# Attention and mixture-of-experts layer on eight cores: a second buffer for the weighted values, and the third projection of a pair of heads four turns earlier

## The chip, the cores and the metric

The kernel runs on the eight NeuronCores of one Trainium2 chip. Every core runs the same program on its own part of the data and none of them waits for another. The time is that of the slowest core, in microseconds (us); the median of three runs counts. A core has five engines that run beside each other and wait for each other by semaphores: PE (TensorE, matmuls), DVE (VectorE), ACT (ScalarE), POOL (GpSimd) and SP (SyncE, which here only issues DMAs). Each works through its instructions strictly in the order in which the program writes them.

## The reference

A transformer layer with the norm behind each of its two parts. First causal attention over 1024 tokens, 16 heads of 64 columns, four batches; then a mixture of 16 experts, of which two per token count, with a shared one beside them. Cut to what matters here:

```python
q = einsum('bse,hde->bhsd', x, Wq) + bq          # k and v likewise
scores = where(causal, -inf, einsum('bhsd,bhtd->bhst', q, k) / scale)
att = softmax(scores) / scale
z = einsum('bhst,bhtd->bhsd', att, v)            # (b, h, s, dh)
z = z.reshape(b, s, h * dh)                      # no transpose: the rows of a head stay together
x = layernorm(x + z @ proj)
x = layernorm(x + ffn(x, ...))                   # top-2 of 16 experts and a shared expert
```

Since `z` is reshaped without a transpose, 16 rows of one head make up the 1024 columns of one row of the matrix that is projected.

## The kernel before

A core has one batch and eight of its heads, as four pairs (`NPAIR`). A pair has eight tiles of 128 queries (`QT`), so there are 32 steps `g` and, with the two heads of a pair, 64 turns (`TURNS`); pair n has the turns 16n to 16n + 15. A loop over the turns is written out for PE, ACT and DVE alike, and tables say at which turn each further piece of work comes: `QK_TURNS` gives the four projections (queries and keys, two halves of the tokens each) of the next pair, as offsets into the pair before it; `OUT_TURN` gives the output projection `project_out(n)` of pair n, at offset 11 of the pair after it; `V_AT` gives the matmuls that weight the values.

One turn, for tile g and head h, runs through the engines like this:

- PE: `transposes` of the probabilities of four turns ago into `ps_t` (L572), then `scores` (L540 where a tile has more than 512 keys, else L518; the mask is added by L503). The scores of tile g wait until the exponentials of tile g - 1 have read the same PSUM bank (`exp_done`). Then `weighted_values` (L592) into `ps_z` and whatever the tables put there, all of it in the one bank `ps_m`: each use of that bank waits until the use before it has been read out (`m_freed`).
- DVE: the second half of the copy of transposed probabilities from `ps_t` to `pt` (L747), the maximum of a score tile (`maxima`, L872), the reciprocal of its row sum, and then for a projection `take_lo` (L856), which takes the low half of the split result and frees `ps_m`.
- ACT: the first half of the copy to `pt` (L745), `exponentials` of the turn before (L770), for a projection `take_hi` (L761), and at the end of a group of two query tiles `take_z` (L783), which copies the weighted values from `ps_z` to `zt`.
- POOL: normalises the probabilities (L340) and splits the weights of the experts in between.
- SP: once the four groups of a pair are in `zt`, four DMAs (L322) carry them into `zs`, in which the rows lie as `project_out` (L604) needs them. Behind them, in the same queue, come the DMAs that swap the heads of the pair after the next.

`zt` has one buffer. So the first group of the next pair, which `take_z` copies at offset 8 of that pair, waits until the four DMAs of the pair before have landed:

```python
    if m == 0:
        at_least(act, z_moved, n * 64)
```

The transposed probabilities are `pt = sb("pt", [P, 2, 2, QT, 2, P])`: partition, head, slot, key tile, query tile of the group, query. Group m of a pair uses slot m % 2 and 2m + 2 key tiles.

Below, border n stands for the turns 16n + 7 to 16n + 13 of pair n, n = 1, 2, 3: there the values of the pair before leave and the new pair's first group comes.

Of the kernel before, what the change touches and what calls it, by code (L numbers as in the profile page):

```python
# [25 lines left out]
P = 128  # L26
BANK = 512
B, S, E = 4, 1024, 128
H, DH = 16, 64
HALVES = CORES // B  # L30
NPAIR = H // 2 // HALVES
T_OUT = NPAIR * P
HCOLS = NPAIR * P
HP = H // 2
QT = S // P
# [19 lines left out]
WGU_STEPS = [STEPS - QT + k for k in (-1, 0, 0, 1, 2, 3, 4, 5, 6)]  # L55
V_TURNS = [0, 1, 2, 3, 4, 5, 5, 6]
WARM_UP = 8
QK_TURNS = [[7, 9, 11, 15]] + [[3, 7, 13, 15]] * (NPAIR - 2)
OUT_TURN = [2 * QT * (n + 1) + 11 for n in range(NPAIR - 1)]
XT_TURN = [min(turn + 6, TURNS - 1) for turn in OUT_TURN]  # L60
GATE_TURN = 2 * QT * (NPAIR - 1) + 3
# [22 lines left out]
for _turn in range(LAST_TURN):  # L84
    _n, _i = divmod(_turn, 2 * QT)
    _at = []
    _at += [("v", t) for t in range(QT) if V_TURNS[t] == _turn]
    if _n + 1 < NPAIR and _i in QK_TURNS[_n]:
        _at += [("qk", _n + 1, QK_TURNS[_n].index(_i))]
    _at += [("out", n) for n in range(NPAIR - 1) if OUT_TURN[n] == _turn]  # L90
# [20 lines left out]
def at_least(engine, semaphore, value):  # L111

    if value > 0:
        engine.wait_ge(semaphore, value)
# [8 lines left out]
def layer(nc, d, out):  # L123
    with ExitStack() as ctx:
        def sb(name, shape, dt=F32):
            return ctx.enter_context(nc.sbuf_tensor(name, shape, dt))
# [4 lines left out]
        def sem(name):  # L131
            return ctx.enter_context(nc.semaphore(name))
# [31 lines left out]
        rowsum = sb("rowsum", [P, 2, RING])  # L164
        rinv = sb("rinv", [P, 2, RING])
        pt = sb("pt", [P, 2, 2, QT, 2, P])
        zt = sb("zt", [P, S])
        zs = sb("zs", [P, HP, 2, DH])
        ident = sb("ident", [P, P])
        hide = sb("hide", [P, 2, 2, P], BF16)  # L170
# [61 lines left out]
        pv_done, z_done, z_moved = sem("pv_done"), sem("z_done"), sem("z_moved")  # L232
# [43 lines left out]
        with nc.Block() as block:  # L276
            @block.sync
            def _(sp):

                sp.dma_start(wqk_raw[:, :, 0:P], d["w_qk"][:, :, 0:P]).then_inc(w0_in, 16)  # L280
                sp.dma_start(xraw[:, BANK:S], d["xT"][:, BANK:S]).then_inc(x_in1, 16)
                sp.dma_start(wv_raw[:, :], d["w_v"]).then_inc(wv_in, 16)
                sp.dma_start(bv[:, :], d["b_v"]).then_inc(bv_in, 16)
                sp.dma_start(wqk_raw[:, :, P:HCOLS], d["w_qk"][:, :, P:HCOLS]).then_inc(wqk_in, 16)
                sp.dma_start(pw[:, :, :], d["proj"]).then_inc(pw_in, 16)
                sp.dma_start(x_tok[:, :, :], d["x_tok"].rearrange("(n p) e -> p n e", p=P)).then_inc(late_in, 16)
                sp.dma_start(gw[:, :], d["gate_w"]).then_inc(late_in, 16)
                sp.dma_start(wd[:, 0:ROUTED, :], d["w_down"]).then_inc(late_in, 16)
                sp.dma_start(wd[:, ROUTED, :], d["ws_down"]).then_inc(late_in, 16)

                def swap_heads(n, chunk):

                    if n > 1:
                        sp.wait_ge(scores_done, 2 * QT * (n - 1))
                    sp.wait_ge(m_freed, M_OF["qk", n, 2 * chunk + 1] + 1)
                    cols = slice(chunk * BANK, (chunk + 1) * BANK)
                    kinds = slice(1 - chunk, 2)
                    for h in range(2):
                        own, other = slice(h * DH, (h + 1) * DH), slice((1 - h) * DH, (2 - h) * DH)
                        sp.dma_start(kq[other, n % 2, :, kinds, cols].bitcast(F32),  # L300
                                     qk[own, n % 2, :, kinds, cols].bitcast(F32)).then_inc(swapped, 16)

                swap_heads(0, 0)
                swap_heads(0, 1)

                sp.wait_ge(wv_split, 1)
                sp.wait_ge(wqk_split, 1)
                sp.wait_ge(lo_split, 4)
                for i in range(2):
                    sp.dma_start(wgu_raw[:, i, 0:ROUTED, :], d["w_gate_up"][i]).then_inc(wgu_in, 16)  # L310
                    sp.dma_start(wgu_raw[:, i, ROUTED, :], d["ws_gate_up"][i]).then_inc(wgu_in, 16)
                swap_heads(1, 0)
                swap_heads(1, 1)
                for n in range(NPAIR):


                    sp.wait_ge(z_done, (n + 1) * MT)
                    if n > 0:
                        sp.wait_ge(m_filled, M_OF["out", n - 1] + 1)
                    for head in range(2):  # L320
                        for odd in range(2):
                            sp.dma_start(zs[odd * DH:(odd + 1) * DH, :, head, :],  # L322
                                         zt[head * DH:(head + 1) * DH, odd * BANK:(odd + 1) * BANK]
                                         .rearrange("p (q r) -> p q r", r=DH)).then_inc(z_moved, 16)
                    if n + 2 < NPAIR:
                        swap_heads(n + 2, 0)
                        swap_heads(n + 2, 1)
                for t in range(NPAIR):
                    sp.wait_ge(ob_done, t + 1)
                    sp.dma_start(out[t * P:(t + 1) * P, :], ob[:, t, :]).then_inc(stored, 16)  # L330
                sp.wait_ge(stored, NPAIR * 16)
# [418 lines left out]
            def _(act):  # L750
# [23 lines left out]
                def take_z(gm):  # L774

                    n, m = divmod(gm, MT)
                    act.wait_ge(pv_done, gm + 1)
                    if m == 0:
                        at_least(act, z_moved, n * 64)
                    rows = 2 * P // H  # L780
                    dst = zt[:, :].rearrange("p (o q i) -> p o q i", o=2, q=HP)[:, :, :, m * rows:(m + 1) * rows]
                    src = ps_z[:, 0:2 * P].rearrange("p (i q o) -> p o q i", q=HP, o=2)
                    nc.scalar.copy(dst, src).then_inc(z_done, 1)  # L783

# [32 lines left out]
                for turn in range(LAST_TURN):  # L817
                    if turn >= T_LAG:
                        copy_probs(act, True, *divmod(turn - T_LAG, 2))
                    if 0 < turn <= TURNS:  # L820
                        exponentials(*divmod(turn - 1, 2))
                    for use in M_AT[turn]:
                        if use[0] == "qk":
                            take_hi(*use[1:])
                        elif use[0] == "xT":
                            rows_hi(*use[1:])
                        elif use[0] == "wT":
                            take_weights(*use[1:])
                    if turn == GATE_TURN + 2:
                        gate_exp(0)  # L830
                    for gm, part in V_AT.get(turn, ()):
                        if part == V_PARTS[gm % MT] - 1:
                            take_z(gm)
                    if turn in FFN_TURNS:
                        silu(FFN_TURNS.index(turn))
                take_z(GROUPS - 1)
                for k in range(len(FFN_TURNS), NT):
                    silu(k)
# [237 lines left out]
def build_program(shapes):  # L1076
    nc = bass.Bass("TRN2", target_bir_lowering=False)
    inputs = {name: nc.dram_tensor(name, shape, F32, kind="ExternalInput").ap() for name, shape in shapes.items()}
    out = nc.dram_tensor("out", (T_OUT, E), F32, kind="ExternalOutput").ap()
    layer(nc, inputs, out)  # L1080
    return nc
# [39 lines left out]
```

## Time and profile before

| | |
|---|---|
| three runs | 199.15, 211.51, 197.43 us; median 199.15 |
| profiled execution | 198.94 us, of which 197.4 us are the span from the first to the last instruction of the slowest core |
| cores | 190.3 to 197.4 us |
| PE busy on the slowest core | 168.3 us, 85% of the span |
| DVE, ACT, POOL busy | 122.1, 102.0, 82.7 us |
| chain that ended last | PE 64%, issue 9%, DVE 9%, ACT 7%, DMA 5% |

The busy times are sums over stages that have different limits. PE's clock is granted by the chip and changes while the kernel runs; the profile shows the clock as a share of full speed, 1.00 at 2.4 GHz and 0.50 at 1.2 GHz, and a mean of these over a stretch in which both occur. The rest of the time of the profiled execution, 1.54 us, lies around the span.

### The profile page before, as it was taken

Reading aid. Unit: us, or ns where it says so; the run is one execution under the profiler, and the core shown is the slowest. Engines: PE = TensorE matmul, PEld = TensorE weight load, DVE = VectorE, ACT = ScalarE, POOL = GpSimd, SP = SyncE. Lnnn points to the kernel's source line nnn. Section 1 sums busy time; section 2 is a strip of 40 time slices with the busy share of each in tenths; the row PEclk is TensorE's granted clock in tenths of the full one; section 3 lists DMA queues with packets and bytes.
Section 4 is the critical chain, followed back from the end, with each engine's and each line's share of the span. In section 5 each row is a group of like instructions: output and inputs, shape, how many; then the busy total and the mean of one; then the engine's idle time right before and its main releaser. Section 6 shows DMA issues by size and latency. Waiting matters only on the chain.

```text
span 197.4 us, 5359 instructions; the slowest of 8 cores (190.3 to 197.4 us)
## 1 busy us (share of the span) xinstructions
PE 168.3 (85%) x1668; PEld 124.1 (63%) x1668; DVE 122.1 (62%) x316; ACT 102.0 (52%) x244; POOL 82.7 (42%) x126
## 2 busy tenths in 40 slices
PE   6399888999994998999499899974997899988780
PEld 2275556667674865765388567554864679988670
DVE  0359967877654478674554787654697325636773
ACT  0554468785554258665442776544576623425300
POOL 7396324445523343522231548976679100010032
PEclk9969999999996699999958999997899999999999
DMA  5799931205435000170520005330000003000000
GB/s 131 189 290 207 219 130 42 70 3 115 100 84 132 0 3 0 38 178 3 144 75 0 0 3 125 90 88 22 5 0 0 3 3 96 12 0 3 0 28 27
DMA packets 15322, 13.12 MB, mean 66 GB/s; under 512 B 9280, under 2 KB 11200, under 8 KB 15296
## 3 DMA queue, kind: packets, MB, share of 16 engines
q1 hardware_dynamic: 15008, 12.53, 25.9%
q10 hardware_dynamic: 288, 0.27, 0.5%
q8 instruction: 14, 0.23, 0.5%
q14 instruction: 12, 0.10, 0.2%
HBM read 4.14 MB, written 0.26 MB: 22 GB/s over the span
## 4 chain that ended last, share of the span: by engine, by line
PE 64%; issue 9%; DVE 9%; ACT 7%; DMA 5%; SPq 2%; POOL 2%; DVEq 0%; POOLq 0%; ACTq 0%
PE ps_z L592 16%; PE ps_t L572 10%; PE ps_s L540 9%; PE ps_m L460 6%; PE ps_s L518 5%; PE ps_m L604 5%; PE ps_s L460 5%; ACT probs L770 3%; DMA zs<-zt 3%; DMA raw<-xT 2%; SPq L322 2%; PE ps_s L503 2%; DVE pt L747 1%; PE ps_z L460 1%; DVE negmax L872 1%
## 5 line engine op out<-in xcount | busy, mean ns | idle before, releaser
L340 POOL TENSOR_SCALAR probs<-probs,rinv 128x128 f32<-128x128 f32 (+7 forms) x64 | 47.7, 746 | 68.1 <-DVE rinv L878 67.9
L872 DVE TENSOR_REDUCE negmax<-ps_s 128x1 f32<-128x128 f32 (+7 forms) x64 | 48.2, 753 | 19.6 <-PE ps_s L503 19.5
L770 ACT ACTIVATE probs<-ps_s,negmax 128x128 f32<-128x128 f32 (+7 forms) x64 | 47.7, 746 | 4.2 <-DVE negmax L872 3.6
L745 ACT COPY pt<-ps_t 128x384 f32<-128x384 f32 (+5 forms) x48 | 23.1, 480 | 32.0 <-PE ps_t L572 31.7
L592 PE MATMUL ps_z<-pt,v 128*64 128x256 f32 (+1 forms) x320 | 38.4, 368 | 1.2 <-DVE pt L747 1.2
L540 PE MATMUL ps_s<-qk 64*128 64x320 f32 (+3 forms) x96 | 29.4, 417 | 8.6 <-ACT probs L770 8.6
L747 DVE COPY pt<-ps_t 128x384 f32<-128x384 f32 (+5 forms) x48 | 26.5, 551 | 15.2 <-PE ps_t L572 15.2
L572 PEld LDWEIGHTS ps_t<-ident,probs 64*128 64x128 f32 x576 | 25.1, 145 | 12.3 <-issue 11.2
L572 PE MATMUL ps_t<-ident,probs 64*128 64x64 f32 x576 | 30.2, 236 | 2.2 <-DVE pt L747 1.2
L540 PE MATMUL ps_s<-kq 64*128 64x320 f32 (+3 forms) x96 | 29.2, 415 | 1.3 <-ACT probs L770 1.3
L592 PEld LDWEIGHTS ps_z<-pt,v 128*64 128x64 f32 x320 | 20.7, 136 | 10.9 <-issue 2.7
L540 PEld LDWEIGHTS ps_s<-qk 64*128 64x128 f32 x96 | 17.3, 212 | 10.2 <-issue 10.0
L540 PEld LDWEIGHTS ps_s<-kq 64*128 64x128 f32 x96 | 17.3, 212 | 2.1 <-issue 1.7
L427 POOL TENSOR_TENSOR veps<-mv,epst 128x1 f32<-128x1 f32 x8 | 1.5, 190 | 36.8 <-DVE mv L890 18.7
L460 PE MATMUL ps_s<-xn,split 128*128 128x256 f32 x108 | 15.4, 289 | 1.7 <-ACT probs L770 1.1
L460 PE MATMUL ps_m<-split 128*128 128x512 f32 x48 | 15.2, 425 | 1.5 <-DVE qk L856 0.7
L460 PEld LDWEIGHTS ps_s<-xn,split 128*128 128x128 f32 x108 | 13.6, 189 | 2.6 <-issue 2.5
L783 ACT COPY zt<-ps_z 128x256 f32<-128x256 f32 x16 | 5.9, 371 | 17.7 <-PE ps_z L592 10.2
L878 DVE RECIPROCAL rinv<-rowsum 128x1 f32<-128x1 f32 x64 | 10.0, 157 | 7.9 <-ACT probs L770 7.3
L503 PE MATMUL ps_s<-hide 64*128 64x128 bf16 (+1 forms) x128 | 13.9, 214 | 0.0
L518 PE MATMUL ps_s<-qk 64*128 64x128 f32 (+3 forms) x96 | 13.3, 346 | 0.1
L770 ACT ACTIVATION_READ_ACCUMULATOR probs<-ps_s,negmax 128x1 f32 x64 | 13.0, 202 | 0.0
(124 smaller groups left out, 207.3 us busy)
## 6 DMA issues: line engine op xcount, KB each, us to landing
kq<-qk SPq DMA_DIRECT2D x8, 512.0 KB, 6.4
kq<-qk SPq DMA_DIRECT2D x8, 256.0 KB, 3.8
zs<-zt SPq DMA_DIRECT2D x16, 128.0 KB, 2.4
raw<-w_gate_up SPq DMA_DIRECT2D x2, 512.0 KB, 5.4
pw<-proj SPq DMA_DIRECT2D x1, 512.0 KB, 9.2
wd<-w_down SPq DMA_DIRECT2D x1, 512.0 KB, 7.9
raw<-w_qk SPq DMA_DIRECT2D x1, 384.0 KB, 8.5
raw<-xT ACTq DMA_DIRECT2D x1, 256.0 KB, 3.4
```

Of the source, the lines that this page charges most:

```text
L340: nc.gpsimd.tensor_scalar(row, row, rinv[:, h, g % RING:g % RING + 1], SCALE, ALU.mult, ALU.mult).then_inc(probs_done, 1)
L460: last = nc.tensor.matmul(bank, a[x], b[y], start=i == 0, stop=i == 2 and not open_end)
L503: last = nc.tensor.matmul(tile[:, first:P], hide[rows, version, 0, :], hide[rows, version, 1, first:P], start=False, stop=version == 1)
L518: nc.tensor.matmul(score_tile(g, h), x[rows[h], 0, qt * P:(qt + 1) * P], y[rows[h], 1, 0:w], start=i == 0, stop=False)
L540: nc.tensor.matmul(score_tile(g, h)[:, keys[s]], source[s][rows[s], x, 0, qt * P:(qt + 1) * P], source[s][rows[s], y, 1, keys[s]], start=i ...
L572: last = nc.tensor.transpose(ps_t[:, half, at:at + DH], probs[rows, head, g % RING, kt * P:(kt + 1) * P], ident[rows, rows])
L592: last = nc.tensor.matmul(ps_z[h * DH:(h + 1) * DH, i0 * P:2 * P], v[:, kt, cols], pt[:, h, gm % 2, kt, i0:2, :].rearrange("p i q -> p (i ...
L745: nc.scalar.copy(dst, src).then_inc(evac_act, 1)
L747: nc.vector.tensor_copy(dst, src).then_inc(evac_dve, 1)
L770: nc.scalar.activation(probs[:, h, g % RING, 0:w], score_tile(g, h), ACT.Exp, bias=negmax[:, h, g % RING:g % RING + 1], accum_out=rowsum[: ...
L872: nc.vector.tensor_reduce(negmax[:, h, g % RING:g % RING + 1], score_tile(g, h), AX.X, ALU.max, negate=True).then_inc(max_done, 1)
L878: nc.vector.reciprocal(rinv[:, h, g % RING:g % RING + 1], rowsum[:, h, g % RING:g % RING + 1]).then_inc(rinv_done, 1)
```

## The change

Two things. `zt` becomes a list of two buffers, used by even and odd pairs. The first is the old one, written as two rows of 512; the second lies in columns of `pt` that nothing uses: slot 0, key tiles 6 and 7 of both heads (slot 0 holds the groups m = 0 and 2, with at most six key tiles). `take_z` then waits for the DMAs of the pair before the last, not of the last. And the third projection of the pairs 2 and 3 moves from offset 13 to offset 9 of the pair before, ahead of that pair's `project_out` in the order of the bank `ps_m`.

```diff
-QK_TURNS = [[7, 9, 11, 15]] + [[3, 7, 13, 15]] * (NPAIR - 2)
+QK_TURNS = [[7, 9, 11, 15]] + [[3, 7, 9, 15]] * (NPAIR - 2)
...
-        zt = sb("zt", [P, S])
+        zt = [sb("zt", [P, 2, BANK]), pt[:, :, 0, QT - 2:QT].rearrange("p h k i q -> p h (k i q)")]
...
                             sp.dma_start(zs[odd * DH:(odd + 1) * DH, :, head, :],
-                                         zt[head * DH:(head + 1) * DH, odd * BANK:(odd + 1) * BANK]
+                                         zt[n % 2][head * DH:(head + 1) * DH, odd]
                                          .rearrange("p (q r) -> p q r", r=DH)).then_inc(z_moved, 16)
...
                     if m == 0:
-                        at_least(act, z_moved, n * 64)
+                        at_least(act, z_moved, (n - 1) * 64)
                     rows = 2 * P // H
-                    dst = zt[:, :].rearrange("p (o q i) -> p o q i", o=2, q=HP)[:, :, :, m * rows:(m + 1) * rows]
+                    dst = zt[n % 2][:, :, :].rearrange("p o (q i) -> p o q i", q=HP)[:, :, :, m * rows:(m + 1) * rows]
```

On PE, at border 1 (and alike at border 2), the difference of the two orders where the projection now stands, behind the scores of the second head of query tile 4 (320 columns) and ahead of those of tile 5 (384):

```order
 L503 MATMUL ps_s<-hide 128x64
 L503 MATMUL ps_s<-hide 128x128
+L460 MATMUL ps_m<-split 128x512 x3
 L540 MATMUL ps_s<-qk 128x384
 L540 MATMUL ps_s<-kq 128x384
```

The three matmuls of the projection came 39 rows later before; now they stand at turn 25, ahead of the scores of turn 26 and of `project_out` at turn 27.

On PE, where they stood, at turn 29:

```order
 L592 MATMUL ps_z<-pt,v 64x256 x2
 L592 MATMUL ps_z<-pt,v 64x128 x2
-L460 MATMUL ps_m<-split 128x512 x3
 L572 MATMUL ps_t<-ident,probs 128x64 x12
 L540 MATMUL ps_s<-qk 128x512
```

Behind the weighted values the transposes of turn 30 now follow at once.

On ACT, border 1, the order before, from the exponential of turn 23 to those of tile 5, with the semaphores waited for:

```order
L770 ACTIVATE probs,rowsum<-ps_s,negmax 128x512 [waits max_done,t_done]
L783 COPY zt<-ps_z 128x16x16 [waits pv_done,z_moved]
L745 COPY pt<-ps_t 128x2x3x64 [waits t_done,pv_done]
L770 ACTIVATE probs,rowsum<-ps_s,negmax 128x640 [waits max_done,t_done] x2
L745 COPY pt<-ps_t 128x2x4x64 [waits t_done,pv_done]
```

And the same place now:

```order
L770 ACTIVATE probs,rowsum<-ps_s,negmax 128x512 [waits max_done,t_done]
L783 COPY pt<-ps_z 128x2x8x16 [waits pv_done]
L745 COPY pt<-ps_t 128x2x3x64 [waits t_done,pv_done]
L770 ACTIVATE probs,rowsum<-ps_s,negmax 128x640 [waits max_done,t_done]
L761 ACTIVATE qk<-ps_m,bqs 128x512 [waits m_filled,scores_done,swapped]
L770 ACTIVATE probs,rowsum<-ps_s,negmax 128x640 [waits max_done,t_done]
```

The wait for `z_moved` is gone from the copy of the weighted values, and the projection's `take_hi` stands between the two exponentials of tile 4. On DVE its `take_lo` moves likewise, from behind the first maximum of tile 7 to behind the first of tile 5. POOL's order is the same, and on SP only the source of two of the four sets of DMAs differs.

## Rows read from the trace of the kernel before

**Rows 1.** Span and mean granted clock of the slowest and fastest core
```profile
core 0: 197.4 us, clock 0.948
...
core 7: 190.3 us, clock 0.990
```

**Rows 2.** Core 0, waits: engine, line, releaser; sum us, times, longest us
```profile
PE ps_s L540 <- ACT probs L770: 9.9, 7, 3.0
...
ACT zt L783 <- DMA zs<-zt: 7.3, 3, 2.6
```

**Rows 3.** Core 0, the chain that ended last, border 1: start us, us, what
```profile
57.76 2.42 DMA zs<-zt
```

**Rows 4.** Core 0, ACT's timeline, border 1: start, us, work [idle before <-releaser]
```profile
60.26 0.37 ACT L783 COPY zt<-ps_z 128x256 f32<-128x256 f32 x1 [2.22 <-DMA zs<-zt]
...
60.89 0.81 ACT L770 ACTIVATE probs<-ps_s,negmax 128x640 f32<-128x640 f32 x1
...
73.84 0.69 ACT L761 ACTIVATE qk<-ps_m,bqs 128x512 fp32r<-128x512 f32 x1 [1.09 <-PE ps_m L460]
```

**Rows 5.** Core 0, PE's timeline, border 1, its end, and border 3
```profile
58.95 0.26 PE L503 MATMUL ps_s<-hide 64*128 64x64 bf16 x2
61.94 0.66 PE L540 MATMUL ps_s<-qk 64*128 64x384 f32 x1 [2.74 <-ACT probs L770]
...
65.49 2.99 PE L604 MATMUL ps_m<-pw,zs 128*128 128x128 f32 x16
...
72.67 0.97 PE L460 MATMUL ps_m<-split 128*128 128x512 f32 x3
...
76.31 0.46 PE L540 MATMUL ps_s<-kq 64*128 64x512 f32 x1 [0.30 <-ACT probs L770]
...
130.44 0.87 PE L592 MATMUL ps_z<-pt,v 128*64 128x256 f32 x8 [0.96 <-DVE pt L747]
...
135.87 0.66 PE L540 MATMUL ps_s<-qk 64*128 64x384 f32 x1 [2.85 <-ACT probs L770]
```

**Rows 6.** Core 0, DVE's timeline, borders 1 and 3
```profile
58.18 0.83 DVE L872 TENSOR_REDUCE negmax<-ps_s 128x1 f32<-128x640 f32 x1 [1.12 <-PE ps_s L503]
...
58.99 0.73 DVE L856 SCALAR_TENSOR_TENSOR qk<-ps_m,bqk,qk 128x512 fp32r<-128x512 f32 x1
...
60.10 0.81 DVE L872 TENSOR_REDUCE negmax<-ps_s 128x1 f32<-128x640 f32 x1
...
72.33 1.08 DVE L872 TENSOR_REDUCE negmax<-ps_s 128x1 f32<-128x896 f32 x1
...
132.16 0.82 DVE L872 TENSOR_REDUCE negmax<-ps_s 128x1 f32<-128x640 f32 x1 [1.11 <-PE ps_s L503]
...
133.53 0.81 DVE L872 TENSOR_REDUCE negmax<-ps_s 128x1 f32<-128x640 f32 x1
```

**Rows 7.** Core 2, PE's timeline, border 3
```profile
134.59 0.41 PE L540 MATMUL ps_s<-qk 64*128 64x384 f32 x1 [2.85 <-ACT probs L770]
...
135.65 0.41 PE L540 MATMUL ps_s<-kq 64*128 64x384 f32 x1
...
136.59 2.05 PE L604 MATMUL ps_m<-pw,zs 128*128 128x128 f32 x16
```

**Rows 8.** Core 0 by stage: us, busy (count) PE, PEld, DVE, ACT, POOL; granted clock, DMA, GB/s
```profile
0.00:16.00 16.00, 10.96 (x46) 6.31 (x46) 6.38 (x13) 5.82 (x11) 10.69 (x23) 0.89 0.76 203
...
43.00:60.00 17.00, 16.20 (x191) 10.77 (x187) 10.59 (x28) 9.70 (x28) 8.30 (x13) 1.00 0.41 95
60.00:80.00 20.00, 17.29 (x171) 13.14 (x173) 13.04 (x27) 11.99 (x26) 7.00 (x11) 0.83 0.11 27
...
97.00:117.00 20.00, 17.22 (x169) 13.18 (x171) 12.54 (x25) 11.70 (x26) 6.30 (x9) 0.83 0.11 27
117.00:134.00 17.00, 14.98 (x190) 10.32 (x186) 11.19 (x34) 8.99 (x27) 14.06 (x21) 1.00 0.41 95
134.00:154.00 20.00, 16.42 (x185) 12.45 (x187) 12.88 (x40) 12.51 (x27) 14.52 (x18) 0.91 0.01 2
```

## The prediction

> **What bounds the kernel now.** I read the spans of the cores first, then who waits for whom, then the chain that ended last, and last the timelines around the waits. The slowest core takes 197.4 us and the fastest 190.3, with the same program; what differs is the granted clock, 0.948 against 0.990 [rows 1]. So two things cost time: work, and clock that isn't granted. From these two cores I price the second. Core 0 lost 0.052 × 197.4 = 10.3 us of clock, core 7 lost 0.010 × 190.3 = 1.9; the difference of 8.4 us of lost clock goes with 7.1 us of span, so a lost microsecond costs 0.85 us.
>
> Who waits: PE, the engine on most of the chain, waits 9.9 us for exponentials, and ACT waits 7.3 us, three times, for the DMAs that empty `zt` [rows 2]. The timelines tie the two together: at border 1 the last DMA lands at 57.76 + 2.42 = 60.18 [rows 3], `take_z` starts at 60.26 after 2.22 us of idle time, and the exponential of tile 4, queued behind it, starts at 60.89 [rows 4]. PE has ended at 59.21 and starts the scores of tile 5 at 61.94, 2.74 us late; at border 3 it is 2.85 [rows 5]. And behind such a stop the clock falls: the mean is 1.00 in the stage 43 to 60 us and 0.83, 0.83 and 0.91 in the three stages that begin with a border [rows 8], which is 3.4 + 3.4 + 1.8 = 8.6 us of lost clock on core 0. The other loss, 0.11 × 16 = 1.8 us, is at the start, where nothing changes.
>
> **The removed wait.** `take_z` of pairs 1, 2 and 3 no longer waits for the last DMAs. What comes last then? At border 1 the maximum of tile 4's first head, done at 58.18 + 0.83 = 59.01 [rows 6]. DVE didn't wait for ACT here, so its times stand. The exponential can then start at about 59.05, 1.84 us earlier. From the start of that exponential to the scores that wait for it the trace has 61.94 - 60.89 = 1.05 us [rows 4, 5], so PE could go on at 60.10: its stop shrinks from 2.74 to 0.9 us. `take_z` (0.37 us) and the copy behind it fit before 59.01.
>
> **The moved projection.** It adds and removes nothing in number: three matmuls, one `take_hi`, one `take_lo`, no DMA; SP's swap for that half waits for the fourth projection, which stays. It now fills PE's stop. It needs `ps_m`, which the second projection's `take_lo` frees at 58.99 + 0.73 = 59.72 [rows 6]; with 0.9 us of matmuls (0.97 less the overlap at the end) [rows 5] PE is through at 60.67, so the scores of tile 5's first head start there and not at 60.10: 1.27 us earlier than now instead of 1.84. `take_hi` runs from 60.72 for 0.69 us, and queued behind it on ACT is the second exponential of tile 4, whose maximum is ready at 60.10 + 0.81 = 60.91 [rows 4, 6]; it starts at 61.35 and PE's second scores of tile 5 at 62.40. From there to the end of `project_out` core 2 shows what it takes at full clock: 0.94 us of scores and 2.05 of `project_out` [rows 7], that is, until 65.39. The DMAs that it needs landed at 60.18, over 3 us before. `take_lo` of the moved projection frees `ps_m` at about 63.2, just before `project_out` wants it at 63.3; 0.1 us of slack, and the copy queued behind that `take_lo` on DVE has 1.5 us until the next transposes want it.
>
> Before, at full clock, the same end would be 61.94 + (136.59 - 134.59) + 2.05 = 65.99 [rows 5, 7]. So up to there a border gains only 0.6 us at full clock: the projection takes 0.57 of the 1.84, and its `take_hi` holds up the second exponential. It is given back at turn 29, where the projection is gone: at least the 0.9 us of PE. At most 1.35: the scores at 76.31, which wait for an exponential [rows 5], had ACT busy with `take_hi` from 73.84 [rows 4] while the maximum was ready at 72.33 + 1.08 = 73.41 [rows 6]; with two copies first that exponential comes at 73.8 and the scores at 74.95. Between 0.9 and 1.35 I take 1.2, as the row shows ACT to be the later one. Border 2 has the same work, and its stage reads like that of border 1, PE 17.22 against 17.29 us busy and 0.83 both times [rows 8]: 0.6 + 1.2 = 1.8 us each.
>
> Border 3 has no projection. Its maxima are done at 132.98 and 134.34 [rows 6]; the exponentials follow at once, and the scores at 134.08 and 135.44. Before, the first was at 135.87 [rows 5], the second at full clock 1.06 later [rows 7], at 136.93. Gain 1.5 us. PE still stops there for 1.1 us.
>
> **The sum at full clock** is 1.8 + 1.8 + 1.5 = 5.1 us.
>
> **The clock.** Does it still fall when the stop is short? At border 1 PE would stop for 0.57 and 0.35 us with work between. The trace of before has a stop of 0.96 us at 130.44 [rows 5], and the stage in which it lies, 117 to 134 us, has 1.00 [rows 8]. So I take it that the clock stays up at borders 1 and 2, and at border 3 too, where 1.1 us is nearest to that row and far from 2.74. The 8.6 us of lost clock then come back at 0.85: 7.3 us. All or nothing of it are the two ends.
>
> Together 5.1 + 7.3 = 12.4, and 197.4 - 12.4 = 185.0 us of span for core 0. From the other side: core 7 without its lost clock would take 190.3 - 1.9 × 0.85 = 188.7, less 5.1 is 183.6, and a core that loses clock at the start as core 0 does has 1.5 more, 185.1. The profiled execution has 198.94 - 197.4 = 1.54 us around the span: 186.5 us. The slowest of eight may lose a little more at the start, so I say **187.0 us**. The median of the runs, 199.15, is 0.2 above the profiled execution; I leave that aside, as 2% (4 us) is about what a measurement of this kernel can tell from no change.
>
> **Rivals.**
> - *The clock falls all the same.* For: it fell after each of the three stops on core 0, and I don't know how short a stop must be. Against: the 0.96 us row. Then only the 5.1 us stay: 193.8 us. With one or two borders recovered, 189 to 191.
> - *The wait is handed on.* `take_hi` and `take_lo` of the moved projection now stand ahead of the exponential and the copy that PE wants at the border. If they come as late as the whole of their length, 0.69 + 0.73 us [rows 4, 6] at borders 1 and 2, and the clock falls too, the gain is 5.1 - 2.8 = 2.3 and the time 196.6: no change. Against it: the maxima come later than ACT needs, by the rows above.
> - *Denser matmuls lower the clock* (slower). If PE, with its stops closed, were granted throughout what it has in the stage 60 to 80, 0.83 [rows 8], from 43 us to the end of the experts' first half at 176 us, 121 us after the change, it would lose 0.17 × 121 × 0.85 = 17.5 us against the forecast: 204 us. It turns slower than before once 14.6 us of clock are lost. Against: the densest stage, 43 to 60 us with PE busy for 16.20 of 17, has 1.00 [rows 8], while the other seven cores run the same program.
>   The Trainium skill ("TensorE: Matmul & The Clock Gate", Part 1, its caveats) says that a current limit takes a die to 13/16 of the clock once three of its cores run dense matmuls; as an estimate from that figure it would be 0.1875 × 121 × 0.85 = 19 us, some 206 us. By that rule, the stage 43 to 60 should show it already, and the trace doesn't agree: 1.00 on the slowest core.
> - *It doesn't do what it says*, because the copy into `pt` waits for something else. The order shows only `pv_done` on it; I give this nothing.
>
> **How the numbers follow.** Forecast, 185 to 188.5: 0.62. The clock falls at some or all borders, 188.5 to 194: 0.24. Handed on, about 196.6: 0.09. Denser, 204: 0.05. The low end is the forecast with 1.35 for 1.2 twice and without the loss at the start, 186.5 - 0.3 - 1.5 = 184.7; the high end takes in the whole of the second case, 193.8. That leaves 0.14 above and a little below: 184.7 to 193.8. Faster by over 2% (under 195.0) is 0.62 + 0.24 = 0.86; within 2% 0.10 (the handed-on case and a mild form of the last one); slower by over 2% 0.04.
>
> **What the profile of the changed kernel would show.** Right: no wait of ACT for `zs<-zt` or its like; at the borders 1 and 2 the projection directly behind the scores with 320 columns, PE's stops under 0.7 us; at border 3 one of about 1.1; granted clock 1.00 in every stage behind 16 us; `project_out` of all three pairs at about 2.05 us, and no longer 2.99. Cores closer together than 7.1 us. Wrong: a clock under 0.9 in a stage with a border, PE waiting for exponentials over 1.5 us there, or `project_out` waiting for `ps_m` or for the DMAs.

## The result, and the profile after

| | before | after |
|---|---|---|
| median of the runs | 199.87 us (4 runs) | 187.86 us (4 runs) |
| profiled execution, span of the slowest core | 198.94, 197.4 | 187.78, 186.2 |
| spans of the cores | 190.3 to 197.4 | 184.7 to 186.2 |

The ratio is 0.9502, 95% interval 0.936 to 0.9644. Here and below the medians are those of all runs, while the ratios leave out executions in which some cores ran at a lower granted clock throughout.

Span and mean granted clock of the fastest and the slowest core after; the 7.1 us between them [rows 1] have become 1.5:

```profile
core 1: 184.7 us, clock 1.000
...
core 6: 186.2 us, clock 0.984
```

Core 6, waits (engine, line, releaser; sum us, times, longest us):

```profile
POOL probs L340 <- DVE rinv L878: 57.7, 49, 2.4
...
PE ps_s L540 <- ACT probs L770: 3.7, 7, 1.1
```

Against [rows 2], PE's wait for exponentials has gone from 9.9 to 3.7 us, its longest from 3.0 to 1.1, and ACT's wait for `zs<-zt` is no longer in the view. The largest wait of all, POOL's 57.7 us, is not what sets the time: PE has 67% of the chain that ended last, and POOL 2%. The page's chain by engine:

```profile
PE 67%; DVE 10%; issue 10%; ACT 6%; DMA 3%; POOL 2%; DVEq 1%; POOLq 0%; SPq 0%; ACTq 0%
```

Core 6 by stage (us, busy time and count of each engine, granted clock, DMA share, GB/s): the start, then a stage from each border on:

```profile
0.00:16.00 16.00, 10.65 (x42) 6.28 (x42) 5.91 (x12) 5.49 (x10) 10.91 (x23) 0.89 0.76 201
60.00:77.00 17.00, 15.38 (x175) 11.08 (x177) 13.18 (x28) 11.45 (x24) 8.08 (x12) 1.00 0.14 34
94.00:111.00 17.00, 16.00 (x193) 11.50 (x192) 13.03 (x29) 12.02 (x25) 7.86 (x10) 1.00 0.13 33
128.00:145.00 17.00, 14.76 (x173) 10.44 (x169) 12.04 (x38) 11.77 (x24) 12.53 (x16) 1.00 0.01 2
```

The 0.83, 0.83 and 0.91 of [rows 8] are 1.00; the 0.89 at the start is still there. PE at border 1, the end of that border, and border 3:

```profile
57.63 0.41 PE L540 MATMUL ps_s<-qk 64*128 64x320 f32 x1
...
59.31 0.26 PE L503 MATMUL ps_s<-hide 64*128 64x64 bf16 x2
...
60.23 0.93 PE L460 MATMUL ps_m<-split 128*128 128x512 f32 x3 [0.66 <-DVE qk L856]
61.09 0.44 PE L540 MATMUL ps_s<-qk 64*128 64x384 f32 x1
...
63.25 0.41 PE L540 MATMUL ps_s<-kq 64*128 64x384 f32 x1 [0.77 <-ACT probs L770]
...
64.42 2.02 PE L604 MATMUL ps_m<-pw,zs 128*128 128x128 f32 x16 [0.28 <-issue]
...
73.53 0.39 PE L540 MATMUL ps_s<-kq 64*128 64x512 f32 x1
...
126.07 0.41 PE L540 MATMUL ps_s<-qk 64*128 64x384 f32 x1 [1.14 <-ACT probs L770]
...
128.25 2.05 PE L604 MATMUL ps_m<-pw,zs 128*128 128x128 f32 x16
```

The stop of 2.74 us [rows 5] has become one of 0.66, in which PE waits for `ps_m`, and one of 0.77; that of 2.85 one of 1.14. `project_out` takes 2.02 us where it took 2.99.

**Where the time came from.** A measure that needs no clock average is the distance on PE from the first scores with 320 columns (offset 8 of the pair, as at 57.63) to the last scores with 512 columns (offset 15, as at 73.53), at each border:

| kernel | border 1 | border 2 | border 3 | sum |
|---|---|---|---|---|
| before, core 0 (clock fallen at all three) | 19.58 | 20.10 | 17.35 | 57.0 |
| before, at full clock | 17.07 | 17.12 | 15.85 | 50.0 |
| after, all cores | 15.90 | 15.52 | 14.33 | 45.75 |

The line "at full clock" is from the cores of before whose clock stayed up (core 7 at border 2, cores 2 and 3 at border 3), and from run e3 below for border 1. The slowest cores differ by 197.4 - 186.2 = 11.2 us, and the borders by 57.0 - 45.75 = 11.25: the gain lies wholly there. 57.0 - 50.0 = 7.0 of it are clock and 50.0 - 45.75 = 4.3 are waits and work. On the cores of before a border with one low stretch of the clock was 1.3 to 1.6 us longer, with two 2.5 to 3.

### The profile page after: what moved, and what is told of

Its sections match the earlier page's. It is cut to its first block, busy times and chain, and to the rows that moved or that the text cites. A ratio compares the mean times of both kernels' runs of the same rounds, so it can differ in the third digit from the quotient of the medians.

```text
span 186.2 us, 5358 instructions; the slowest of 8 cores (184.7 to 186.2 us)
## 1 busy us (share of the span) xinstructions
PE 162.0 (87%) x1668; PEld 118.4 (64%) x1668; DVE 121.0 (65%) x316; ACT 102.8 (55%) x244; POOL 82.8 (44%) x126
## 4 chain that ended last, share of the span: by engine, by line
PE 67%; DVE 10%; issue 10%; ACT 6%; DMA 3%; POOL 2%; DVEq 1%; POOLq 0%; SPq 0%; ACTq 0%
PE ps_z L592 18%; PE ps_t L572 10%; PE ps_s L540 8%; PE ps_m L460 7%; PE ps_s L518 5%; PE ps_s L460 5%; PE ps_m L604 4%; ACT probs L770 4%; DMA raw<-xT 3%; DVE qk L856 2%; PE ps_s L503 2%; DVE pt L747 1%; PE ps_z L460 1%; POOL rstd L430 1%; PE ps_t L678 1%
## 5 line engine op out<-in xcount | busy, mean ns | idle before, releaser
L340 POOL TENSOR_SCALAR probs<-probs,rinv 128x128 f32<-128x128 f32 (+7 forms) x64 | 47.6, 746 | 57.9 <-DVE rinv L878 57.7
L572 PEld LDWEIGHTS ps_t<-ident,probs 64*128 64x128 f32 x576 | 23.5, 139 | 10.8 <-issue 9.7
L572 PE MATMUL ps_t<-ident,probs 64*128 64x64 f32 x576 | 28.7, 229 | 1.4 <-DVE pt L747 1.2
L540 PE MATMUL ps_s<-kq 64*128 64x320 f32 (+3 forms) x96 | 26.0, 376 | 2.6 <-ACT probs L770 2.5
L540 PE MATMUL ps_s<-qk 64*128 64x320 f32 (+3 forms) x96 | 26.3, 380 | 1.1 <-ACT probs L770 1.1
L540 PEld LDWEIGHTS ps_s<-kq 64*128 64x128 f32 x96 | 15.1, 186 | 3.6 <-issue 3.2
L540 PEld LDWEIGHTS ps_s<-qk 64*128 64x128 f32 x96 | 15.1, 186 | 3.2 <-issue 3.0
L503 PE MATMUL ps_s<-hide 64*128 64x128 bf16 (+1 forms) x128 | 13.3, 208 | 0.0
L518 PEld LDWEIGHTS ps_s<-qk 64*128 64x128 f32 x96 | 8.6, 186 | 4.3 <-issue 3.9
```

The source lines that it names most:

```text
L340: nc.gpsimd.tensor_scalar(row, row, rinv[:, h, g % RING:g % RING + 1], SCALE, ALU.mult, ALU.mult).then_inc(probs_done, 1)
L503: last = nc.tensor.matmul(tile[:, first:P], hide[rows, version, 0, :], hide[rows, version, 1, first:P], start=False, stop=version == 1)
L518: nc.tensor.matmul(score_tile(g, h), x[rows[h], 0, qt * P:(qt + 1) * P], y[rows[h], 1, 0:w], start=i == 0, stop=False)
L540: nc.tensor.matmul(score_tile(g, h)[:, keys[s]], source[s][rows[s], x, 0, qt * P:(qt + 1) * P], source[s][rows[s], y, 1, keys[s]], start=i ...
L572: last = nc.tensor.transpose(ps_t[:, half, at:at + DH], probs[rows, head, g % RING, kt * P:(kt + 1) * P], ident[rows, rows])
```

## The experiments

**The parts by themselves.** Theory: the buffer closes the stops, and the clock follows. Rival: the clock falls anyway, or the moved projection is what counts.

e1, the change without the projection's move:

```diff
-QK_TURNS = [[7, 9, 11, 15]] + [[3, 7, 9, 15]] * (NPAIR - 2)
+QK_TURNS = [[7, 9, 11, 15]] + [[3, 7, 13, 15]] * (NPAIR - 2)
```

> The second buffer alone; the third projection stays at offset 13. Theory (the removed wait carries the gain, and PE's stops of about 1 us don't cost clock): at borders 1 and 2 PE stops 0.9 us at the scores of tile 5 instead of 2.74, the end of project_out comes 1.0 us earlier at full clock, at border 3 1.5 us; 3.5 us of work and 7.3 us of lost clock, so about 188 us, within 1 us of the changed kernel, granted clock 1.00 in all stages with a border. Rival (the projection in the stop is what holds the clock up): stages with borders 1 and 2 below 0.9, 193 to 195 us. Rival (the projection carries much of the gain): 190 us or more with the clock at 1.00.

Measured: 190.34 us, ratio 0.957 (0.9516 to 0.9623). The borders take 16.36, 16.08 and 14.33 at full clock, but two cores at border 1 (17.9) and two at border 2 (17.63) lost the clock. Core 0 is one of them; its PE at border 1, then that stage:

```profile
59.37 0.41 PE L540 MATMUL ps_s<-qk 64*128 64x384 f32 x1 [0.98 <-ACT probs L770]
...
61.57 0.65 PE L540 MATMUL ps_s<-kq 64*128 64x384 f32 x1 [0.81 <-ACT probs L770]
```

```profile
58.00:66.00 8.00, 6.21 (x57) 5.27 (x55) 5.02 (x11) 3.40 (x8) 3.63 (x6) 0.79 0.37 92
```

Two stops under 1 us, with 1.4 us of work between, can be enough; at border 2 the second stop is 0.52 us, and two of eight cores lost the clock there too. Here the second stop is followed by matmuls of 0.65 us where 0.41 is full clock.

e2, the kernel before with only that line changed to offset 9:

> The third projection at offset 9 alone; one buffer as before. Theory: ACT still waits for the DMAs at all three borders, about 7 us in sum; take_hi now delays the second exponential of tile 4 by 0.7 us, the place where it stood gives 1.2 us back, so about 0.8 us each at borders 1 and 2. PE's stop at borders 1 and 2 is cut into about 0.6 and 1.3 us with the projection between; if that holds the clock there, 191 to 192 us; if the clock falls all the same, 197 us. Border 3 stays as before in both cases. Rival (the projection is worth nothing or harms without the buffer): 199 us or more.

Measured: 194.65 us, ratio 0.9815 (0.9772 to 0.9858), so a gain, but not clearly one of 2%. ACT still waits three times for the DMAs, 7.1 us in all on the slowest core. Core 0, PE at borders 1 and 3, then the two stages:

```profile
58.86 0.94 PE L460 MATMUL ps_m<-split 128*128 128x512 f32 x3 [0.66 <-DVE qk L856]
...
60.95 0.41 PE L540 MATMUL ps_s<-qk 64*128 64x384 f32 x1 [1.15 <-ACT probs L770]
...
128.90 0.66 PE L540 MATMUL ps_s<-qk 64*128 64x384 f32 x1 [2.92 <-ACT probs L770]
```

```profile
60.00:77.00 17.00, 14.92 (x184) 11.05 (x184) 11.87 (x26) 12.28 (x26) 7.33 (x9) 1.00 0.13 32
126.00:145.00 19.00, 15.51 (x161) 12.06 (x163) 13.56 (x41) 10.77 (x25) 12.46 (x17) 0.82 0.04 10
```

The projection splits the stop, and the clock held on 13 of 16 borders 1 and 2 (16.8 to 17.0 us each), with the wait still there. At border 3, which has no projection, the stop stayed and six of eight cores lost the clock.

**The clock alone.** e3: the kernel before, with nine matmuls of zeros into the free bank `ps_m` in each stop; their results are not used, and every wait stays.

```diff
+FILL_TURNS = [2 * QT * (n + 1) + 9 for n in range(NPAIR - 1)]
...
+                def fill(n):
+                    pe.wait_ge(m_freed, M_OF["out", n])
+                    for i in range(9):
+                        nc.tensor.matmul(ps_m[:, :], zeros[:, 0:P], zeros[:, :], start=True, stop=True)
...
                         scores(turn)
+                    if turn in FILL_TURNS:
+                        fill(FILL_TURNS.index(turn))
```

> The kernel before, with nine matmuls of zeros (128 x 512, bf16) into the bank of the projections in PE's stop at each border, some 2 us; they add work and change no result, and ACT's wait for the DMAs stays as it is. Theory (the stop costs its own time and, apart from that, 8.6 us of lost clock at 0.85): ACT still waits 7 us for the DMAs, the scores of tile 5 start where they started, the clock is 1.00 in the stages with a border, and the time falls by up to 7 us to about 192 us. Rival (the lost clock is an accompaniment that costs little, and the gain of the change is the shorter chain of waits): 198 to 200 us.

Measured: 192.58 us, ratio 0.9739 (0.9669 to 0.9809): a gain, though the interval just reaches past 2%; by the medians 6.2 us less than before's 198.78. Core 5, a wait, PE at border 1 and the stages:

```profile
ACT zt L791 <- DMA zs<-zt: 7.1, 3, 2.5
```

```profile
57.91 0.41 PE L546 MATMUL ps_s<-qk 64*128 64x320 f32 x1
...
60.52 2.10 PE L472 MATMUL ps_m<-zeros 128*128 128x512 bf16 x9 [0.66 <-DVE qk L864]
62.57 0.42 PE L546 MATMUL ps_s<-qk 64*128 64x384 f32 x1
...
64.56 2.05 PE L610 MATMUL ps_m<-pw,zs 128*128 128x128 f32 x16
```

```profile
60.00:78.00 18.00, 16.72 (x180) 11.65 (x182) 13.47 (x28) 11.95 (x26) 7.52 (x12) 1.00 0.14 35
94.00:113.00 19.00, 17.48 (x188) 11.84 (x186) 14.00 (x29) 12.45 (x26) 7.73 (x10) 1.00 0.15 37
130.00:148.00 18.00, 15.52 (x189) 11.36 (x189) 12.45 (x39) 12.28 (x26) 13.78 (x18) 1.00 0.01 2
```

ACT waits as long as before, and about half of the whole gain is there: with matmuls of zeros in PE's stops the clock was 1.00 at all 24 borders. That the clock followed the stops, and what it cost, is shown by this.

f4: e1 with three such matmuls at borders 1 and 2, so filling without the projection. f1 is the changed kernel again, on the same chip.

> The second buffer alone, with the projection where it was (offset 13), and three matmuls of zeros at borders 1 and 2 where the change puts the projection. Theory (with the buffer alone the clock fell at 4 of 16 borders because PE stopped there twice, 0.98 and 0.8 or 0.5 us; what fills the first stop holds the clock): no border with a fallen clock, distances 16.36 and 16.08 us at borders 1 and 2 on all cores, and 188.5 to 189.5 us. Rival (the clock there hangs on chance and not on the filling): again about a quarter of the borders at 17.6 to 17.9 us, 190.3 us.

> The changed kernel once more, on the same chip as the three that follow, so that these can be compared with it: about 187.9 us, ratio to the kernel before about 0.95. The distance on PE from the first scores of tile 4 to the last of tile 7 (turns 24 to 31) at borders 1, 2, 3: 15.90, 15.52, 14.33 us on all cores, if the clock stays at 1.00 there.

Measured: f4 188.89 us, 0.9504 (0.9473 to 0.9536); f1 188.15, 0.9439 (0.9396 to 0.9482). In f4 the borders are those of e1 at full clock, 16.36, 16.08 and 14.33, now on every core; core 0, the stage that read 0.79 in e1:

```profile
58.00:66.00 8.00, 6.74 (x78) 5.28 (x77) 5.55 (x13) 4.46 (x10) 3.63 (x6) 1.00 0.36 89
```

So the moved projection does two things. It holds the clock, which e1 lost at 4 of 16 borders 1 and 2. And it shortens border 1 by 16.36 - 15.90 = 0.46 and border 2 by 16.08 - 15.52 = 0.56, about 1.0 us.

**What is left at border 1.** f3 lets `take_hi` of the moved projection wait behind tile 4's second exponential. In ACT's loop:

```diff
+                    for use in M_AT.get(turn - 1, ()):
+                        if use[0] == "qk" and use[1] > 1 and use[2] == 2:
+                            take_hi(*use[1:])
...
-                        if use[0] == "qk":
+                        if use[0] == "qk" and use[1] > 1 and use[2] == 2:
+                            continue
+                        elif use[0] == "qk":
```

> The changed kernel with one thing turned round on ACT: take_hi of the moved projection comes behind the second exponential of tile 4, not ahead of it; the matmuls stay at offset 9. Theory (PE's 0.77 us stop ahead of the second scores of tile 5 is the price of that take_hi): this stop goes, but project_out then waits for take_lo, which DVE cannot start before it has taken the maximum of tile 5, so only 0.1 to 0.4 us of border 1 and 2 is won, 187.2 to 187.8 us. Rival (the whole 0.7 us per border is won): 186.4 us.

Measured: 187.81 us, 0.9446 (0.9417 to 0.9474), no different from f1. Core 0, PE, border 1:

```profile
58.95 0.93 PE L460 MATMUL ps_m<-split 128*128 128x512 f32 x3 [0.67 <-DVE qk L861]
...
61.46 0.41 PE L540 MATMUL ps_s<-kq 64*128 64x384 f32 x1 [0.25 <-ACT probs L770]
...
63.11 2.02 PE L604 MATMUL ps_m<-pw,zs 128*128 128x128 f32 x16 [0.76 <-DVE qk L861]
```

The stop of 0.77 is 0.25, and 0.76 us stand ahead of `project_out`, which waits until `take_lo` has freed `ps_m`. The border gained 0.04 us: once the exponential is early, the bank sets the end.

f2 puts the projection one turn later (`[[3, 7, 10, 15]]`).

> The changed kernel with the third projection one turn later, at offset 10: on PE behind the first scores of tile 5, on ACT its take_hi behind the second exponential of tile 4, on DVE its take_lo behind the second maximum of tile 5. Theory (what the projection is worth hangs on its take_lo being through before project_out wants the bank): PE stops 0.9 us ahead of the first scores of tile 5 and then waits for that take_lo ahead of project_out by 1 us or more; borders 1 and 2 get 0.3 to 1 us longer each, 188.5 to 190 us. Rival (take_hi ahead of the second exponential is what costs, so one turn later is better): borders 1 and 2 shorter by up to 0.5 us, 187 us.

Measured: 194.64 us, 0.9733 (0.97 to 0.9766). Core 0, PE, then DVE:

```profile
59.31 0.41 PE L540 MATMUL ps_s<-qk 64*128 64x384 f32 x1 [0.97 <-ACT probs L770]
...
64.69 2.02 PE L604 MATMUL ps_m<-pw,zs 128*128 128x128 f32 x16 [2.27 <-DVE qk L856]
```

```profile
62.53 0.95 DVE L872 TENSOR_REDUCE negmax<-ps_s 128x1 f32<-128x768 f32 x1
63.57 0.75 DVE L856 SCALAR_TENSOR_TENSOR qk<-ps_m,bqs,qk 128x512 fp32r<-128x512 f32 x1
```

`take_lo` stands behind a maximum of 0.95 us, `project_out` waits for it for 2.27, and the clock fell at 11 of 16 borders 1 and 2. Even where it held, they took 17.40 and 17.55, more than before. This is the *handed on* rival, the fallen clock included, one turn away from the place chosen.

e5 moves the first pair's `project_out` out of the way, to offset 13, and the transpose behind it with it:

```diff
-OUT_TURN = [2 * QT * (n + 1) + 11 for n in range(NPAIR - 1)]
+OUT_TURN = [2 * QT * (n + 1) + (13 if n == 0 else 11) for n in range(NPAIR - 1)]
-XT_TURN = [min(turn + 6, TURNS - 1) for turn in OUT_TURN]
+XT_TURN = [min(turn + (8 if turn % (2 * QT) == 13 else 6), TURNS - 1) for turn in OUT_TURN]
```

> The changed kernel with project_out of pair 0 (border 1 only) two turns later, at offset 13, and the transpose behind it at offset 21; borders 2 and 3 as in the changed kernel. Theory (at borders 1 and 2 of the changed kernel project_out waits for the take_lo of the moved projection, which DVE reaches late; 64.42 us against 64.08 us for the end of the mask, some 0.5 us, and ACT and DVE stand idle meanwhile): border 1 gets shorter than border 2 by 0.4 to 1 us, the whole by as much, about 187.2 us. Rival (the chain over the exponentials sets the pace there anyway): no difference between the borders, 187.8 us.

Measured: 190.46 us, 0.9617 (0.9567 to 0.9667). The theory fell: border 1 took 16.32 instead of 15.90, the stretch from it to border 2 18.05 instead of 17.1, and three cores lost the clock at border 1, behind stops of 0.66, 0.77 and 0.66 us.

**The start.** PE multiplies zeros there eight times (`WARM_UP`) and then, on core 6, waits 3.48 us for data:

```profile
1.88 3.57 PE L466 MATMUL ps_z<-zeros 128*128 128x512 bf16 x8 [1.88 <-DVE zeros L998]
8.93 1.53 PE L476 MATMUL ps_s<-split 128*128 128x512 f32 x4 [3.48 <-DVE split L1003]
```

g1 makes it 16, to take that stop away; g0 is the changed kernel on the same chip.

> The changed kernel with 16 matmuls of zeros at its start and not 8. What is left of lost clock lies at the start: PE stops there for 2 to 3.5 us behind these matmuls until the first tokens are split, and on some cores the clock then falls for one stretch, which costs 1.5 us at a border. Theory (filling that stop holds the clock there too): they end at about 7.2 us instead of 5.45, no core below 0.98 in the first 16 us, the slowest core 0.5 to 1.5 us faster, 186.7 to 187.5 us. Rival (the slowest core is late at the start for its inputs, not for its clock): the clock is mended and the time is as before, 188 us.

> The changed kernel again, to compare the next one with on the same chip: about 188 us, two to four cores with a granted clock of 0.89 in the first 16 us, no border with a fallen clock.

Measured: g1 201.56 us (201.23 to 202.9), g0 188.75, 0.9483 (0.9428 to 0.9538). g1 met neither expectation. The profiled execution, core 0, PE's start, and two stages:

```profile
1.88 5.78 PE L466 MATMUL ps_z<-zeros 128*128 128x512 bf16 x16 [1.88 <-DVE zeros L998]
7.86 1.17 PE L476 MATMUL ps_s<-split 128*128 128x512 f32 x4 [0.20 <-ACT split L813]
```

```profile
0.00:12.00 12.00, 9.02 (x32) 4.48 (x34) 4.13 (x9) 5.37 (x9) 7.26 (x22) 1.00 0.75 200
60.00:150.00 90.00, 84.39 (x892) 59.32 (x890) 59.28 (x150) 54.44 (x130) 45.63 (x64) 0.81 0.23 54
```

The start has its clock, and then 0.81 is granted from about 12 us to between 171 and 179, on all eight cores; in the other five runs four or six cores had a mean of about 0.85. Two runs ask what sets this off: h1, 16 matmuls in the kernel before, and h2, 12 in the changed one.

> The kernel before, with its long stops at the borders, and 16 matmuls of zeros at its start. With 16 of them the changed kernel ran at a granted clock of 0.81 from 12 us to 160 us on all cores. Theory (the unbroken work at the start, on all cores at once, sets this off; the borders have no part in it): 0.81 here too on most cores from about 12 us on, and some 208 to 212 us. Rival (it takes the denser borders of the changed kernel): clock as in the kernel before, 197 to 199 us.

> The changed kernel with 12 matmuls of zeros at its start, half way between 8 and 16; they end at about 6.5 us and leave PE a stop of 1 to 2.5 us. Theory (the unbroken work at the start sets off the clock of 0.81): with a stop left, most cores stay at 1.00 and the slowest core gains some of the 1.5 us that a fallen clock at the start costs, 187 to 187.8 us. Rival (any more work at the start sets it off): 0.81 again and 201 us.

Measured: h1 208.97 us (200.86 to 210.12), with cores at 0.82 to 0.85 in four of its five runs. h2 200.96 (187.15 to 201.08); in two of its six runs no core fell, and they took 187.15 and 188.11, ratio 0.9446 (0.9353 to 0.954), like the changed kernel. h1, core 2, from the start to the first border:

```profile
12.00:60.00 48.00, 46.00 (x424) 30.58 (x426) 33.13 (x75) 27.23 (x71) 21.46 (x27) 0.81 0.44 104
```

h2, cores of one die:

```profile
core 0: 199.4 us, clock 0.847
core 1: 199.1 us, clock 0.845
core 2: 184.8 us, clock 0.999
```

It comes with the kernel before too, ahead of the first border. So the closed stops are not needed for it. Nor is a denser start: with eight matmuls at the start, cores of the changed kernel fell to 0.82 to 0.85 in 4 of 16 runs (two as f1, two as g0; they took 200.45 to 203.46 us). With 12 it was 4 of 6, with 16 all 6: a denser start makes it frequent. Whether the closed stops make it more frequent is not settled; the kernel before took over 208 us in 3 of 44 runs.

## Why the prediction was right or wrong, point by point

- *What bounds the kernel: work and clock that isn't granted.* Shown: e3 gives back the clock alone, and the borders of the changed kernel the rest.
- *The clock, 7.3 us.* Measured 7.0 on core 0. The size was right, the reason too weak, and so the size in part luck. One stop of 0.96 us with 1.00 around it was taken to say that short stops are safe. At border 3 a single one of 1.14 us lost nothing on eight cores, but e1's pairs, 0.98 with 0.81 at border 1 and with 0.52 at border 2, lost it at 4 of 16 borders. What made borders 1 and 2 safe was something in the first stop, the projection (48 of 48 borders in the profiles of after, f1 and g0) or zeros (f4), as long as no third stop follows (e5). The prediction let the projection shorten the stops, but by its reason e1 would have been safe too. Not every run of the changed kernel kept its clock: in the one of 190.17 us a core had 0.966 and took 188.6; where it fell isn't shown.
- *The work, 1.8 + 1.8 + 1.5 = 5.1 us.* Measured 1.17 + 1.60 + 1.52 = 4.3. Border 3 was met, its stop 1.14 for 1.1. **Border 1 is the step that failed**, by 0.6, and the term in it that failed is the 0.6 us up to the end of `project_out`. From the scores with 320 columns to that end it takes 64.42 + 2.02 - 57.63 = 8.81 us now, and at full clock before, in e3, 64.56 + 2.05 - 57.91 = 8.70: nothing is gained there. (At border 2 it is 8.43 on core 6 against 8.75 on core 7 of before, 0.3 gained.) The give-back where the projection stood, forecast as 1.2, was 1.28 at either border. The second scores of tile 5 and `project_out` were to start 62.40 - 59.21 = 3.19 and 63.34 - 59.21 = 4.13 us after the end of the scores of tile 4. They start 63.25 - 59.57 = 3.68 and 64.42 - 59.57 = 4.85 after it. What came in between is in core 6's ACT and DVE:

```profile
61.64 0.69 ACT L761 ACTIVATE qk<-ps_m,bqs 128x512 fp32r<-128x512 f32 x1 [1.24 <-PE ps_m L460]
62.23 0.79 ACT L770 ACTIVATE probs<-ps_s,negmax 128x640 f32<-128x640 f32 x1
```

```profile
62.09 0.96 DVE L872 TENSOR_REDUCE negmax<-ps_s 128x1 f32<-128x768 f32 x1 [0.74 <-PE ps_s L503]
63.21 0.16 DVE L878 RECIPROCAL rinv<-rowsum 128x1 f32<-128x1 f32 x1 [0.16 <-ACT probs L770]
63.31 0.75 DVE L856 SCALAR_TENSOR_TENSOR qk<-ps_m,bqs,qk 128x512 fp32r<-128x512 f32 x1
```

  `take_hi` began 61.64 - 61.16 = 0.48 us behind the projection's end, where the prediction allowed 0.05, so the exponential behind it was late. `take_lo` stands behind the maximum of tile 5 and a reciprocal that waits for that exponential; it ended 64.06 - 59.57 = 4.49 us after the scores of tile 4, where 63.2 - 59.21 = 4.0 was forecast. The order on the engines was right; the hand-over from PE to ACT was priced too low, and a row of before had 73.84 - (72.67 + 0.97) = 0.20 for it [rows 4, 5]. At border 2 the same hand-over takes 94.40 - (93.27 + 0.93) = 0.20, and PE's second stop there is 0.49 us:

```profile
93.27 0.93 PE L460 MATMUL ps_m<-split 128*128 128x512 f32 x3 [0.66 <-DVE qk L856]
...
94.40 0.69 ACT L761 ACTIVATE qk<-ps_m,bqs 128x512 fp32r<-128x512 f32 x1 [0.96 <-PE ps_m L460]
```

  So 0.28 of the 0.77 belongs to border 1 alone, and it is there on all eight cores. `take_hi` waits for three semaphores in turn. The trace has ACT's first wait done at 61.21 and the second only at 61.53, although the scores that it asks for were long done; at border 2 it follows within 0.06 us. Why ACT pauses there isn't shown. f3 shows that without the late exponential the bank would have set the end all the same.
- *The moved projection* was worked into the borders and not totalled apart. By itself it is worth 0.46 and 0.56 us (f4 against after), and it holds the clock.
- *The start, 1.5 us for a core that loses clock there.* Too much. Three cores of after (3, 4 and 6) had 0.89 in the first 16 us and took 185.2 to 186.2 us, 185.6 in the mean; the other five took 184.7 to 185.9, 185.3 in the mean. That is 0.3 us for 1.8 of lost clock, less than the cores of one kind differ among themselves, and not 0.85 for one. A likely reason, not tested: at the start PE waits 3.48 us for data ahead of its first real matmuls. The 1.5 set the low end and the check from core 7, not the sum.
- *The sum*, 12.4 us, was 1.2 too large (11.2); the 0.5 us added for the slowest core took back part of that, by luck. So 187.0 was said and 187.86 measured. Of the signs named, PE's stops under 0.7 us were missed at border 1 (0.77).
- *The rivals.* The clock didn't fall at a border of the profiled execution; f2 and e5 show how near it was. The handed-on wait is there in part: 0.77 us of PE's stops. For *denser matmuls* the weighing went astray. The Trainium skill ("TensorE: Matmul & The Clock Gate", Part 1, its caveats) gives 13/16 of the clock, 0.8125, for a die whose cores run dense matmuls; the trace of before showed 1.00 in the densest stage and was read as against it. The 0.81 of g1 and h1 agrees with that figure. That it takes a whole die doesn't agree: in h2 two cores of a die have 0.85 over the span and a third 1.00. A stage at 1.00 speaks only for the program that ran it.

Not settled: what sets off the 0.81, and why on some cores only in h2. Not tried: a second `zt` in memory of its own.

## What to carry to other kernels

Price a wait on the bounding engine twice, as time and as clock: here the clock was 7.0 of 11.2 us, and matmuls of zeros in the stop recovered it with the wait left in place. Work moved into such a stop is worth more than its own length, provided the chain behind it (bank, readers on two engines) is followed to the next user; one turn later (f2) about half of the gain was gone, 0.9733 against 0.9439. Price each hand-over between engines from a row of the trace, and take the exchange rate between clock and time from the stage in which it is applied.

## What the runs showed of the hardware

Two stops of 0.98 and 0.81 us, with 1.4 us of work between, can cost the clock (2 of 8 borders 1 in e1; with a second stop of 0.52, 2 of 8 borders 2), and three of 0.66, 0.77 and 0.66 too (3 of 8 in e5). A single stop of 1.14 us at border 3 didn't, in eight profiles with eight cores each. A lost stretch at a border costs about 1.5 us, 1.3 to 1.6 on the cores of before. More matmuls of zeros at the start, meant to raise the clock, made a level of 0.81 frequent that lasted some 160 us: 4 of 16 runs of the changed kernel with 8 of them, 4 of 6 with 12, 6 of 6 with 16. In the profile of g1 it was on all eight cores, in those of h1 and h2 on two cores of one die. In h2's, the two took 199.1 and 199.4 us, and the other two of that die 184.5 and 184.8.
